# SP fetches feature 26 of all eight odd chunks, its first rows issued between the weight loads

### What does this kernel compute?

```python
e = jnp.stack([tbl_0[ids[:, 0]], tbl_1[ids[:, 1]], ..., tbl_26[ids[:, 26]]], axis=1)
interactions = jnp.einsum('bfd,bgd->bfg', e, e)
flat_interactions = interactions[:, _TRIU_I, _TRIU_J]
z = jnp.concatenate([e.reshape(B, -1), flat_interactions], axis=1)
h = jnp.concatenate([z, dense_ctx], axis=1)              # 2048 x 3823
h = jnp.maximum(h @ W_top1 + b_top1, 0.0)                # 512
h = jnp.maximum(h @ W_top2 + b_top2, 0.0)                # 256
y = h @ W_top3
```

### What does the change do?

SP fetches feature 26 of chunk 1 too, so GpSimd gathers 424 features instead of 425. The list of row numbers is loaded ahead of the weight tiles instead of behind them. The first fetch has become a generator: SP issues four of its rows ahead of each weight tile from the fifth tile on (112 rows for 28 tiles), and the last 16 rows behind the weights. Row numbers are loaded into registers 32 at a time, before 16. The buffers' turn is shifted by one to match.

```diff
--- before.py
+++ after.py
@@ -46,10 +46,10 @@
 DW = NF + SHIFTS
 AHEAD = 6
 FETCHED = NF - 1
-FETCH_FROM = 1
 FETCH_BUFFERS = 2
-FETCHES = NC // 2 - FETCH_FROM
-IDS_AT_ONCE = 16
+FETCHES = NC // 2
+IDS_AT_ONCE = 32
+ROWS_PER_TILE = 4
 LAST_BUFFER = (FETCHES - 1) % FETCH_BUFFERS
 LAST_GROUPS = {1: 1, 3: 2, 6: 3}
 STAGE = 4
@@ -175,26 +175,40 @@
             def fetch(n):
 
                 if n >= FETCH_BUFFERS:
-                    earlier = 2 * (n - FETCH_BUFFERS + FETCH_FROM) + 1
+                    earlier = 2 * (n - FETCH_BUFFERS) + 1
                     sp.wait_ge(x_turned, (earlier + 1) * NF)
-                for r in range(0, P, IDS_AT_ONCE):
-                    _, rows_of = nc.values_load_multi_w_load_instructions(
-                        fetch_ids[n:n + 1, r:r + IDS_AT_ONCE], engines=[mybir.EngineType.SP],
-                        min_val=0, max_val=t[f"tbl_{FETCHED}"].shape[0] - 1,
-                        skip_runtime_bounds_check_because="ids are row numbers of their tables")
-                    for i, row in enumerate(rows_of):
-                        sp.dma_start(fetched[r + i:r + i + 1, n % FETCH_BUFFERS, :],
-                                     t[f"tbl_{FETCHED}"][bass.ds(row, 1), :]).then_inc(fetched_rows[n], 16)
+                for r in range(P):
+                    if r % IDS_AT_ONCE == 0:
+                        _, rows_of = nc.values_load_multi_w_load_instructions(
+                            fetch_ids[n:n + 1, r:r + IDS_AT_ONCE], engines=[mybir.EngineType.SP],
+                            min_val=0, max_val=t[f"tbl_{FETCHED}"].shape[0] - 1,
+                            skip_runtime_bounds_check_because="ids are row numbers of their tables")
+                    sp.dma_start(fetched[r:r + 1, n % FETCH_BUFFERS, :],
+                                 t[f"tbl_{FETCHED}"][bass.ds(rows_of[r % IDS_AT_ONCE], 1), :]).then_inc(fetched_rows[n], 16)
+                    if n == 0:
+                        yield
                 sp.wait_ge(fetched_rows[n], 16 * P)
                 sp.sem_inc(fetched_done, 1)
+
+            def finish(rows_left):
+                for _ in rows_left:
+                    pass
 
             sp.dma_start(idx[0][:, :], ids[0]).then_inc(idx_in[0], 16)
             sp.dma_start(ident[:, :], t["ident"]).then_inc(ident_in, 16)
             sp.dma_start(idx[1][:, :], ids[1]).then_inc(idx_in[1], 16)
+            odd = t["ids"].rearrange("(m s p) f -> m s p f", s=2, p=P)
+            sp.dma_start(fetch_ids[:, :], odd[:, 1, :, FETCHED],
+                         allow_slow_non_contiguous=True).then_inc(fetch_ids_in, 16)
+            first_rows = fetch(0)
             w2_tiles = t["W_top2"].rearrange("(t k p) n -> t p k n", p=P, k=H1 // H2)
             for k in range(NT):
                 n, stage, a = tile_rows(k), w_stage[:, k % STAGE], (k - NF) * P
                 if k >= STAGE:
+                    if k == STAGE:
+                        sp.wait_ge(fetch_ids_in, 16)
+                    for _ in range(ROWS_PER_TILE):
+                        next(first_rows)
                     sp.wait_ge(w_high, k - STAGE + 1)
                     wait_whole(sp, k - STAGE)
                 if k < NF:
@@ -205,12 +219,9 @@
                     sp.dma_start(stage.rearrange("p (k n) -> p k n", n=H2), w2_tiles[k - NK]).then_inc(w_in[k % STAGE], 16)
             sp.dma_start(b2[:, :], t["b_top2"].to_broadcast([P, H2])).then_inc(consts_in, 16)
             sp.dma_start(w3[:, :], t["W_top3"].to_broadcast([P, H2])).then_inc(consts_in, 16)
-            odd = t["ids"].rearrange("(m s p) f -> m s p f", s=2, p=P)
-            sp.dma_start(fetch_ids[:, :], odd[FETCH_FROM:, 1, :, FETCHED],
-                         allow_slow_non_contiguous=True).then_inc(fetch_ids_in, 16)
-            sp.wait_ge(fetch_ids_in, 16)
-            for n in range(FETCHES):
-                fetch(n)
+            finish(first_rows)
+            for n in range(1, FETCHES):
+                finish(fetch(n))
             sp.wait_ge(y_copied, 1)
             sp.dma_start(out.rearrange("(c p) o -> c (p o)", p=P), yt).then_inc(stored, 16)
             sp.wait_ge(stored, 16)
@@ -234,9 +245,9 @@
                         bass.IndirectOffsetOnAxis(ap=idx[par][:, f:f + 1], axis=0),
                     ).then_inc(gathered[slot], 16)
 
-            for par in range(2):
-                gathers(0, par, first=True)
-            with pool.Fori(FETCH_FROM, NC // 2) as m:
+            gathers(0, 0, first=True)
+            gathers(0, 1, first=True, but=(FETCHED,))
+            with pool.Fori(1, NC // 2) as m:
                 gathers(m, 0)
                 gathers(m, 1, but=(FETCHED,))
 
@@ -247,10 +258,10 @@
                 slot, use = slot_of(par, f)
                 source = rows[:, slot, :]
                 if buffer is not None and par == 1 and f == FETCHED:
-                    pe.wait_ge(fetched_done, m - FETCH_FROM + 1)
+                    pe.wait_ge(fetched_done, m + 1)
                     source = fetched[:, buffer, :]
                 elif buffer is not None and slot == slot_of(1, FETCHED)[0]:
-                    pe.wait_ge(gathered[slot], (m * (USES - 1) + FETCH_FROM + use + 1) * 16)
+                    pe.wait_ge(gathered[slot], (m * (USES - 1) + use + 1) * 16)
                 else:
                     pe.wait_ge(gathered[slot], (m * USES + use + 1) * 16)
                 if f % GROUP == 0 and not (isinstance(m, int) and m == 0 and par == 0 and f == 0):
@@ -413,11 +424,11 @@
 
             pe.wait_ge(ident_in, 16)
             first_chunk()
-            chunk(0, 1, first=True)
+            chunk(0, 1, first=True, buffer=0)
             with pe.Fori(0, (FETCHES - 1) // FETCH_BUFFERS) as k:
                 for buffer in range(FETCH_BUFFERS):
                     for par in range(2):
-                        chunk(k * FETCH_BUFFERS + (FETCH_FROM + buffer), par, buffer=buffer)
+                        chunk(k * FETCH_BUFFERS + 1 + buffer, par, buffer=(1 + buffer) % FETCH_BUFFERS)
             chunk(NC // 2 - 1, 0, buffer=LAST_BUFFER)
             last_chunk()
             pe.wait_ge(y_done, NC)
```

### What does the profiler show before the change?

One profiled execution on the slowest core, in us unless ns is written; L12 is line 12 of the kernel. 1 busy time (PEld: TensorE's weight loads), 2 busy tenths in 40 slices (PEclk: granted clock), 3 DMA queues, 4 the chain that ended last, 5 costly groups with the idle time before them and its releaser, 6 DMA issues.

```text
span 562.9 us, 12469 instructions
## 1 busy us (share of the span) xinstructions
PE 519.1 (92%) x2689; PEld 483.3 (86%) x2689; DVE 303.9 (54%) x799; ACT 263.1 (47%) x760; POOL 401.4 (71%) x429
## 2 busy tenths in 40 slices
PE   1877999899999999999998999989999999999996
PEld 0767989799998989889898999979899898988894
DVE  5775536455453645636364454635546364555664
ACT  5885535345443434535353443525444343544561
POOL 6777777777777777777777777777777777777600
PEclk9999999999999999999999999999999999999999
DMA  6884222222222222122212212222122222222200
GB/s 181 271 268 100 54 54 57 57 55 54 58 55 54 53 59 54 52 56 56 54 53 55 56 53 54 57 55 53 52 59 54 54 55 57 53 54 56 53 2 1
DMA packets 27026, 37.83 MB, mean 67 GB/s; under 512 B 14552, under 2 KB 16360, under 8 KB 26984
## 3 DMA queue, kind: packets, MB, share of 16 engines
q0 software_dynamic: 13600, 27.88, 19.0%
q1 hardware_dynamic: 8295, 9.19, 5.3%
q10 hardware_dynamic: 5088, 0.33, 0.6%
HBM read 37.35 MB, written 0.01 MB: 66 GB/s over the span
## 4 chain that ended last, share of the span: by engine, by line
PE 69%; DMA 17%; issue 6%; ACT 3%; DVE 2%; POOL 2%; POOLq 0%; ACTq 0%; SPq 0%; DVEq 0%
PE acc L273 15%; DMA rows<-in_tbl_dram,idx 13%; PE acc L274 13%; PE acc L275 13%; PE gram L286 9%; PE x_turned_bank L258 7%; DMA arena<-in_w_dram 3%; PE acc L305 2%; PE acc L309 2%; PE acc L306 2%; POOL rows L232 2%; PE misc L316 1%; ACT w_high L450 1%; PE misc L331 1%; PE misc L327 1%
## 5 line engine op out<-in xcount | busy, mean ns | idle before, releaser
L232 POOL DMA_INDIRECT rows<-in_tbl_dram,idx x425 | 401.2, 944 | 131.9 <-issue 108.3
L273 PE MATMUL acc<-w_high,x_split 128*128 128x512 f32 x432 | 197.4, 457 | 1.9 <-DVE x_split L552 1.9
L274 PE MATMUL acc<-w_low,x_split 128*128 128x512 f32 x432 | 173.1, 401 | 0.0
L275 PE MATMUL acc<-w_high,x_split 128*128 128x512 f32 x432 | 172.4, 399 | 0.0
L462 ACT ACTIVATE arena<-gram 32x108 f32<-32x108 f32 x512 | 128.7, 251 | 73.5 <-PE gram L286 63.3
L574 DVE TENSOR_TENSOR arena<-gram,arena 32x108 f32<-32x108 f32 x512 | 135.4, 264 | 29.7 <-ACT arena L462 24.1
L552 DVE TENSOR_TENSOR x_split<-x_turned_bank,x_split 128x512 fp32r<-128x512 f32 (+1 forms) x112 | 75.1, 671 | 112.4 <-ACT x_split L441 112.4
L273 PEld LDWEIGHTS acc<-w_high,x_split 128*128 128x128 f32 x432 | 132.1, 306 | 3.1 <-DVE x_split L552 2.2
L274 PEld LDWEIGHTS acc<-w_low,x_split 128*128 128x128 f32 x432 | 134.5, 311 | 0.2
L275 PEld LDWEIGHTS acc<-w_high,x_split 128*128 128x128 f32 x432 | 131.9, 305 | 0.4
L441 ACT CAST x_split<-x_turned_bank 128x512 fp32r<-128x512 f32 (+1 forms) x112 | 63.9, 570 | 103.1 <-PE x_turned_bank L258 88.4
(11 more groups left out here) (48 smaller groups left out, 280.1 us busy)
## 6 DMA issues: line engine op xcount, KB each, us to landing
fetched_rows<-in_tbl_dram SPq DMA_DIRECT2D x896, 0.5 KB
arena<-in_w_dram SPq DMA_DIRECT2D x27, 256.0 KB, 3.5
rows<-in_tbl_dram,idx POOLq DMA_INDIRECT x425, 2.5
packed<-in_dense_ctx_dram ACTq DMA_DIRECT2D x64, 2.0 KB
arena<-in_w_tail_dram SPq DMA_DIRECT2D x2, 256.0 KB, 3.9
arena<-in_W_top_dram SPq DMA_DIRECT2D x2, 256.0 KB, 6.1
arena<-in_w_tail_dram SPq DMA_DIRECT2D x1, 224.0 KB, 3.8
idx<-in_ids_dram ACTq DMA_DIRECT2D x14, 13.5 KB
```

The costliest lines, as they stand in the source:

```text
L232: nc.gpsimd.indirect_dma_start(rows[:, slot, :], None, t[f"tbl_{f}"], bass.IndirectOffsetOnAxis(ap=idx[par][:, f:f + 1], axis=0),).then_in ...
L273: nc.tensor.matmul(acc[par][:, :], xh, w1h[:, f, :], start=f == 0, stop=False)
L274: nc.tensor.matmul(acc[par][:, :], xh, w1l[:, f, :], start=False, stop=False)
L275: nc.tensor.matmul(acc[par][:, :], xl, w1h[:, f, :], start=False, stop=False)
```

### How fast was the old version?

| | us |
| --- | --- |
| median of 3 runs | 564.67 (564.58 to 564.98) |
| the profiled execution: time | 564.74 |
| its span | 562.9 |
| TensorE matmul busy | 519.1 (92%) |
| TensorE weight load busy | 483.3 (86%) |
| VectorE busy | 303.9 (54%) |
| ScalarE busy | 263.1 (47%) |
| GpSimd busy | 401.4 (71%) |

### What was expected?

GpSimd's gathers, at a 1.25 us pitch, were taken to bound the kernel. Late weights add +33 us, the removed gather gives -1.25 us, extra SP waits cost some: about +33 us on 564.7 us, 598 us (586 to 606).

### Did it help?

Slower: a run takes 5.4% more time than it did.

| | before | after |
| --- | --- | --- |
| median | 564.72 us | 595.41 us (595.07 to 596.77, 4 runs) |
| ratio to before, 95% interval | | 1.0545 (1.0532 to 1.0559) |
| profiled execution, its span | 564.74, 562.9 | 596.77, 595.0 |
| last weight tile issued by SP, end | 41.27 us | 74.41 us |
| first gram starts on TensorE | 49.18 us | 79.42 us |

The change costs 30.7 us, 5.45%.

The account below looks back on a forecast made before the run.

Parts of the forecast that it names:

- GpSimd sets the pace: GpSimd's gathers, to about 530 us: one gather fewer moves the end by 1.25 us, provided nothing else stops the gathers.
- The row issues hold up the weights: SP's queue in the loading stage: four row issues ahead of each tile send the last weight tile out about 34 us later.
- A row was priced at 0.43 us: SP's single-row issues: sixteen rows take 6.90 us, 0.43 us each; a weight issue is taken as a row issue.
- the loads of row numbers at 4.5 to 9 us: SP ahead of the last weight tile: three more loads of 32 row numbers, between 4.5 and 9 us.
- the first row at about 9 us: SP's start: the first row, 6.7 us after the list was asked for, now comes about 9 us into the span.
- the last tile at about 75 us: SP's last weight tile: goes out at about 75 us after 140 issues, 60 us, and the loads; 34 us later than before.
- The first gram at about 83 us: TensorE's first gram: waits for the last split tile, would start at about 83 us, where it started at 49.18 us.
- the gathers held by the transposes behind it: GpSimd's 41st gather, with nine slots: needs the transposes just behind the first gram, so it slips with the gram.
- a margin of 1 us: GpSimd's 41st gather, at 53.07 us before: slips by about 34 us less a margin of 1 us.
- Nothing to catch up by: GpSimd from the 41st gather on: gathers run at 1.25 us pitch again, so the +33 us delay stays.
- a cost of extra waits on SP: SP: some cost of extra waits, unsized, included in the sum of about +33 us.
- The strongest way to the other side: SP's gaps: rows fit in, weights keep pace, only the removed gather counts, 563.4 us; faster by over 0.2% had chance 0.04.

### Why was the prediction right?

The kernel was forecast at 598 us (586 to 606) and took 595.41 us, against 564.72 us before. The main cause of the 30.7 us is SP's own issue time: 112 single-row issues at 0.41 us and four loads of 32 row numbers at 2.1 us now stand ahead of the last weight tile, whose issue ends at 74.41 us and not at 41.27 us. With the first fetch made one transfer (the lookup for chunk 1 left out) and everything else kept, the kernel took 564.47 us against 565.50 us; with three rows per tile, not four, it took 583.02 us.

**GpSimd sets the pace, so a removed gather gains its pitch of 1.25 us if nothing stops the gathers.** Right: with the row issues taken out the gain was 1.03 us (ratio 0.998, 0.997 to 0.9989). The gathers had no break in that run's trace.

**The row issues hold up the weights.** Right, and nearly in size. A row was priced at 0.43 us (0.41 measured), the loads of row numbers at 4.5 to 9 us for the three behind the first (6.4 measured), the first row at about 9 us (7.70), the last tile at about 75 us (74.4, 33.1 us later where 34 was forecast). The Trainium skill's "DMA: Bandwidth & Descriptors", in "Issuing engines are not separate DMA queues", says that DMAs started by ScalarE, SP or GpSimd run on the same 16 DMA engines, and that the sequencer's time to start a DMA is usually small beside the DMA. Issue by issue that holds for a weight tile here (0.36 us, and 2.7 us from issue to landing); it is their sum in one queue that counts: four row issues take 4 x 0.41 = 1.64 us per tile, and a tile's whole pace before was about 1.2 us.

**The first gram at about 83 us, and the gathers held by the transposes behind it, with a margin of 1 us.** This step missed, in the path more than in the size. The gathers already stood at the transposes ahead of the gram: the 37th gather needs the first of them, and started at 79.40 us, when the gram was only about to begin. The 41st, which does need the transposes behind the gram (from 82.78 us on), found them done and came at its pitch at 84.39 us. So the gathers didn't hang on the last weight tile, which the gram waits for. By the chain of waits they hung on the 30th, two tiles earlier: its landing, its split, the split of chunk 0's last rows behind it on VectorE, chunk 0's last products, the transposes. These are pieces of that chain after the change (start, length, what):

```profile
69.75 2.48 DMA arena<-in_w_tail_dram
73.49 0.69 DVE w_low L577
74.18 0.48 DVE x_split L563
74.70 0.80 PE acc L284
78.92 0.87 PE x_turned_bank L269 x4
```

The 30th tile's issue, the first of chunk 0's last nine products, the transposes and the 37th gather stand so in the timelines, first before the change (the tile is the last of three), then after:

```profile
36.09 2.02 SPq L203 DMA_DIRECT2D arena<-in_w_tail_dram  x3
44.71 0.62 PE L273 MATMUL acc<-w_high,x_split 128*128 128x512 f32 x1 [1.86 <-DVE x_split L552]
47.07 0.60 PE L258 MATMUL x_turned_bank<-ident,rows 128*128 128x128 f32 x4
48.07 0.94 POOL L232 DMA_INDIRECT rows<-in_tbl_dram,idx  x1 [0.30 <-issue]
```

```profile
69.75 0.33 SPq L217 DMA_DIRECT2D arena<-in_w_tail_dram  x1
74.70 0.80 PE L284 MATMUL acc<-w_high,x_split 128*128 128x512 f32 x1 [4.42 <-DVE x_split L563]
78.72 1.06 PE L269 MATMUL x_turned_bank<-ident,rows 128*128 128x128 f32 x4
79.40 0.94 POOL L243 DMA_INDIRECT rows<-in_tbl_dram,idx  x1 [10.81 <-PE x_turned_bank L269]
```

The end of the tile's issue moved by 70.08 - 38.11 = 31.97 us, the transposes by 31.65 us, the gather by 31.33 us: a margin of 0.3 us at that gather, where 1 us was taken for the 41st. The size came out near the forecast all the same, because the 30th tile was late by nearly as much as the last (32.0 and 33.1 us).

The gram itself began at 79.42 us. The forecast kept the time from the last tile's issue to the gram, 49.18 - 41.27 = 7.9 us; it fell to 5.0 us, and in the same traces the last two tiles landed in 2.7 us (median) where they took 6.1 us before. Against that, TensorE's granted clock had fallen in the stage in which it waited for weights. The trace's stretches from 60 to 90 us after the change (start, end and length, us, then busy us of TensorE's matmuls and weight loads, VectorE, ScalarE and GpSimd, the clock, DMA share, GB/s):

```profile
60.00:70.00 10.00, 6.72 (x20) 5.06 (x19) 4.06 (x6) 3.81 (x7) 3.89 (x5) 0.66 0.47 138
70.00:80.00 10.00, 5.58 (x17) 4.33 (x17) 3.93 (x6) 4.60 (x9) 0.60 (x1) 0.67 0.34 103
80.00:90.00 10.00, 9.34 (x50) 8.89 (x50) 5.88 (x19) 5.38 (x19) 7.56 (x9) 0.99 0.22 55
```

From 74.70 to 78.70 us, while the last first-layer products ahead of the transposes run, the granted clock is 0.50 throughout, the lower level (1.2 GHz). They start 0.43 us apart (75.30, 75.73); at full clock (2.4 GHz) such products start 0.24 us apart. The nine of them took 78.72 - 74.70 = 4.02 us, where the same nine took 47.07 - 44.71 = 2.36 us before. So about 1.7 us of the gathers' 31.3 us is the clock's, an estimate from these two stretches. It is a consequence of the late weights and a small part of the loss.

**Nothing to catch up by.** Right: the 41st gather was 31.32 us later than before, and no later gather came closer than that less the removed one's 1.25 us. The sum from this trace is 31.3 - 1.25 = 30.1 us, where the medians differ by 30.7 us; the 0.6 us between them is open. The forecast's sum, 33 - 1.25 = 31.75 us, was brought to about 33 us by a cost of extra waits on SP that no row gave; SP waited only 0.6 us ahead of the last tile. The profiled execution, the slowest of four, has one more break: its gathers lose 1.8 us between 184 and 195 us, behind a stretch in which TensorE waited 2.1 us for a gathered row and then ran at a granted clock of 0.66. Its time is 1.4 us above the median, and the break isn't needed for the median's cost.

**The strongest way to the other side, that the rows fit into SP's gaps (563.4 us), failed.** Before the change a tile went out every 1.2 us, of which its own issue is about 0.4 us; four rows with 1.64 us don't fit into the 0.8 us that are left. In all SP waited 25.5 us before its last tile, and the rows and loads need 112 x 0.41 + 4 x 2.1 = 54 us.

That time on SP is enough, without the many row transfers, is shown by a kernel with 28 single rows instead of 112, but a register load ahead of each tile: its last tile went out 72.3 us later than before and it took 632.12 us (run once), against 565.89 us. That the transfers add nothing in the changed kernel itself is read from its trace: ahead of the last tile SP waits for nothing but the list of row numbers (0.6 us), the weight tiles land sooner than before (2.7 us median, not 3.5), and a row issue costs what it cost before without weights beside it (0.41 and 0.43 us). Whether the rows could be issued by another engine at no cost wasn't tried.

### What carries over to other kernels?

An engine that issues DMAs in order has a budget between two issues that matter: count the issues (0.4 us each here) plus the register loads against the pace that the consumer needs, even if the bytes are tiny. One piece of work moved off a saturated engine gains one pitch (here 1 us), and that is lost many times over when the engine that takes it feeds the start of the kernel (here 30.7 us). If the bottleneck engine has no slack behind the start, a delay there comes out at the end in full.

### What did the runs show of the hardware?

- A load of consecutive row numbers from SBUF into SP's registers took 1.23 us for 16 (median of 56 in the kernel before) and 2.12 us for 32 when the first number stood at a multiple of 16 in its list. With the start moving by one number from load to load, 21 of 28 loads of 16 took about 3.46 us; the seven short ones were those that began at a multiple of four numbers (16 bytes), 1.14 to 1.18 us. So such a load was dearer by a factor of about three here if it began off that grid (one run, 28 loads). 3.46 / 16 = 0.22 us for each number.
- The Trainium skill's "Runtime: NRT & Kernel Launch", in "Instruction fetch mechanics", gives about 200 ns a register for a TENSOR_LOAD, "even for bulk". The loads from SBUF off the grid come to about that (0.22 us); those on the grid took a third of it (1.23 / 16 = 0.08 us).
- TensorE's granted clock was 0.66 to 0.69 in each 10 us from 40 to 80 us, while TensorE waited again and again for weights (it was busy 4.4 to 7.6 us of each 10 us). It was at the lower level, 0.50 (1.2 GHz), through the products from 74.70 to 78.70 us, and 0.99 from 80 to 90 us, when all weights were in.
